# A graph layer on one core: no selected supertile in the first turn, and the count of late edges in six pieces

## The diff under test

Supertile 11 of the first turn is fetched like the others, and the selection begins with the second turn, so its counters of semaphores shift by one turn. The four pieces of `hl_lo` are made in steps 4 to 7 instead of 0 to 3. `count_missed` is cut into six pieces, done at the ends of steps 6 to 11. The loads of the second turn's source indices (`load_picks(1, ...)`) come after the load of its second chunk of edge features.

```diff
         def fetched(it, j):
-            return TILES - PICK_TILES if j == PICK and not (isinstance(it, int) and it == LOOPS) else TILES
+            return TILES - PICK_TILES if j == PICK and picking(it) else TILES
+        def picking(it):
+            return not (isinstance(it, int) and it in (0, LOOPS))
...
             if isinstance(it, int) and it == 0 and j < PICK:
-                return (0, BATCH_AT_0[j - RAW]) if j >= RAW else None
+                return None
...
-            sp.wait_ge(pick0_stored, 16)
-            load_picks(0, 0)
-            load_picks(0, 1)
...
             next_chunk(1, 0)
-            next_picks(1, 0)
             next_chunk(1, 1)
+            sp.wait_ge(picks_stored, 16)
+            load_picks(1, 0)
+            load_picks(1, 1)
             sp.wait_ge(table_stored, 16 * NGRP)
             sp.wait_ge(split_done, RAW)
             sp.dma_start(hl_y[:, :], x_rows).then_inc(x_loaded, 16)
-            next_picks(1, 1)
             next_chunk(1, 2)
...
-            def count_missed():
+            def count_missed(k):
+                if k == 0:
                     # rel < 0, rel >= WIN, and their sum: 1612 columns each
+                elif k <= len(PARTS):
                     # one compare of dst_i and one sum, for part k - 1
+                else:
                     # the total, the matmul that sums it over partitions, two flags
...
-                if raw(it, j):
-                    c0, c1 = PIECES[j]
+                if isinstance(it, int) and it == 0 and RAW <= j < 2 * RAW:
+                    c0, c1 = PIECES[j - RAW]
                     dve.wait_ge(hl_out_act, (NGRP + 1) // 2)
                     dve.tensor_tensor(hl_lo[:, c0:c1], hl_y[:, c0:c1], hl_hi[:, c0:c1],
                                       ALU.subtract).then_inc(split_done, 1)
...
-                if at_first(it, j, BODY) and j == BODY - 1:
-                    count_missed()
+                if at_first(it, j, BODY) and j >= BODY - COUNT_STEPS:
+                    count_missed(j - (BODY - COUNT_STEPS))
```

More of the change, by code:

```diff
@@ L70, in build_gnn_layer @@
     BATCH = [range(NUNIT * i // BODY, NUNIT * (i + 1) // BODY) for i in range(BODY)]
-    BATCH_AT_0 = [range(NUNIT * i // (PICK - RAW), NUNIT * (i + 1) // (PICK - RAW)) for i in range(PICK - RAW)]
     PIECES = [(NBLK * i // RAW * H, NBLK * (i + 1) // RAW * H) for i in range(RAW)]
     assert RAW == CHUNK and RAW < SLOTS and CHUNKS == 3 and PICK == BODY - 1
+    COUNT_STEPS = len(PARTS) + 2
+    assert RAW + COUNT_STEPS < BODY
     WEIGHT_LOADS = 7
@@ L178, in build_gnn_layer @@
         raw_ready = sem("raw_ready")
-        pick0_stored = sem("pick0_stored")
         raw_placed = sem("raw_placed")
@@ L240, in fetched @@
         def fetched(it, j):
-            return TILES - PICK_TILES if j == PICK and not (isinstance(it, int) and it == LOOPS) else TILES
-        PER_TURN = [sum(16 * fetched(0, j) for j in range(BODY) if j % SLOTS == s) for s in range(SLOTS)]
-        def landed(it, j):
-            upto = sum(16 * fetched(0, i) for i in range(j + 1) if i % SLOTS == j % SLOTS)
-            return it * PER_TURN[j % SLOTS] + upto
+            return TILES - PICK_TILES if j == PICK and picking(it) else TILES
+        def picking(it):
+            return not (isinstance(it, int) and it in (0, LOOPS))
+        PER_TURN = [sum(16 * (TILES if j != PICK else TILES - PICK_TILES) for j in range(BODY) if j % SLOTS == s)
+                    for s in range(SLOTS)]
+        def landed(it, j):
+            if isinstance(it, int) and it == 0:
+                return 16 * TILES * (1 + j // SLOTS)
+            upto = sum(16 * (TILES if i != PICK else TILES - PICK_TILES)
+                       for i in range(j + 1) if i % SLOTS == j % SLOTS)
+            first = 16 * PICK_TILES if j % SLOTS == PICK % SLOTS else 0
+            return it * PER_TURN[j % SLOTS] + upto + first
         def rbf_of(j):
@@ L262, in to_come @@
             return TAIL - j if isinstance(it, int) and it == LOOPS else BODY
-        def picking(it):
-            return not (isinstance(it, int) and it == LOOPS)
         def raw(it, j):
@@ L406, in next_picks @@
             def next_picks(it, k):
-                sp.wait_ge(hot_ready, (it - 1) * NUNIT + (NUNIT if k else BATCH[2][0]))
-                sp.wait_ge(picks_stored, 16)
+                sp.wait_ge(hot_ready, (it - 2) * NUNIT + (NUNIT if k else BATCH[2][0]))
                 load_picks(it, k)
             next_chunk(1, 0)
-            next_picks(1, 0)
             next_chunk(1, 1)
+            sp.wait_ge(picks_stored, 16)
+            load_picks(1, 0)
+            load_picks(1, 1)
             sp.wait_ge(table_stored, 16 * NGRP)
@@ L522, in _ @@
             picked = picked_src.rearrange("i (e g) -> i e g", g=PICK_TILES)
-            act.dma_start(picked[0, :, :], picks[0, PICK // CHUNK, :, col:col + PICK_TILES]).then_inc(pick0_stored, 16)
             act.wait_ge(weights_loaded, 16 * WEIGHT_LOADS)
@@ L545, in step @@
                 if j == PICK and picking(it):
-                    act.wait_ge(pick_turned, it + 1)
+                    act.wait_ge(pick_turned, it)
                     act.wait_ge(msg_ready, n - SLOTS + 1)
@@ L556, in step @@
                 if j == PICK - 1 and picking(it):
-                    act.wait_ge(hot_used, it * NUNIT + NUNIT)
+                    act.wait_ge(hot_used, it * NUNIT + PAIRS)
                     act.activation(pick_sb[:, :], pick_ps[:, 0:PICK_COLS], ACT.Copy).then_inc(pick_copied, 1)
@@ L690, in raw_product @@
                 last.then_inc(raw_ready, 1)
+            pe.sem_inc(hot_used, PAIRS)
             def pick_units(it, units):
                 if units[0] == 0:
-                    if at_first(it, 0, 1):
+                    if isinstance(it, int) and it == 1:
                         pe.wait_ge(split_done, RAW)
@@ L698, in pick_units @@
                     else:
-                        pe.wait_ge(pick_placed, it)
+                        pe.wait_ge(pick_placed, it - 1)
                 for u in units:
-                    pe.wait_ge(hot_ready, it * NUNIT + u + 1)
+                    pe.wait_ge(hot_ready, (it - 1) * NUNIT + u + 1)
                     for b in range(*UNITS[u]):
@@ L710, in pick_turn @@
             def pick_turn(it):
-                pe.wait_ge(pick_copied, it + 1)
+                pe.wait_ge(pick_copied, it)
                 cols = pick_sb[:, :].rearrange("h (e g) -> h e g", g=PICK_TILES)
@@ L864, in make_onehot @@
                                   ALU.is_equal).then_inc(done, 1)
-            def count_missed():
[L868 to L873, removed]
+            def count_missed(k):
+                if k == 0:
+                    link(dve.tensor_scalar(missed[:, :], rel[:, :], 0.0, None, ALU.is_lt))
+                    link(dve.scalar_tensor_tensor(out=missed[:, :], in0=rel[:, :], scalar=float(WIN),
+                                                  in1=missed[:, :], op0=ALU.is_ge, op1=ALU.add))
+                    link(dve.tensor_reduce(counts[:, 1:2], missed[:, :], AX.X, ALU.add))
+                elif k <= len(PARTS):
+                    it, _, g1 = PARTS[k - 1]
                     cols = slice((it * BODY + SPLIT_AT) * TILES, NSUP * TILES)
@@ L876, in count_missed @@
                                            ALU.is_lt))
[L877 to L884, removed]
+                    link(dve.tensor_reduce(counts[:, 1 + k:2 + k], below[:, cols], AX.X, ALU.add))
+                else:
+                    dve.tensor_reduce(counts[:, 0:1], counts[:, 1:2 + len(PARTS)], AX.X, ALU.add)\
+                       .then_inc(missed_counted, 1)
+                    dve.wait_ge(missed_summed, 1)
+                    dve.tensor_scalar(any_missed[:, :], count_ps[0:1, 1:2], 0.0, None, ALU.is_gt)\
+                       .then_inc(flag_ready, 1)
+                    dve.tensor_scalar(none_late[:, :], count_ps[0:1, 0:1], 0.0, None, ALU.is_equal)\
+                       .then_inc(flag_ready, 1)
             def pick_hots(it, units):
@@ L891, in pick_hots @@
                     if u in (0, BATCH[2][0]) or u == units[0]:
-                        dve.wait_ge(src_loaded[src_buf(u)], it * 16 + 16)
+                        dve.wait_ge(src_loaded[src_buf(u)], it * 16)
                     if u == NUNIT - 1:
[L894 to L897, removed]
+                        dve.wait_ge(hot_used, (it - 1) * NUNIT + PAIRS)
+                    elif u or not isinstance(it, int) or it > 1:
+                        dve.wait_ge(hot_used, (it - 1) * NUNIT + u + (1 if u >= PAIRS else 0))
                     dve.tensor_tensor(hot_ring[:, hot_place(u):hot_place(u) + b1 - b0, :],
@@ L914, in step @@
                 if picking(it) and j == PICK:
-                    dve.wait_ge(pick_placed, it + 1)
+                    dve.wait_ge(pick_placed, it)
                 dve.tensor_tensor(msg_sb[:, place, :], w_ps[place][:, :], hl_src[:, j % SLOTS, :],
                                   ALU.mult).then_inc(msg_ready, 1)
```

(4 more changed lines are left out.)

## The computation

```python
w = silu(rbf @ We1 + be1) @ We2 + be2          # one row of 128 per edge
m = w * (h[src] @ Wlin)                        # a gather of node rows by src
agg = segment_sum(m, dst, num_segments=6250)   # dst is sorted
out = silu(agg @ Wn1 + bn1) @ Wn2 + bn2
x = layernorm(h + (h + out))
```

## Baseline

| What | Before |
|---|---|
| time, median of 3 runs | 1894.12 us (1894.06 to 1895.49) |
| the profiled execution's own time | 1890.41 us |
| its span | 1888.6 us |
| busy TensorE (PE) / VectorE (DVE) / GpSimd (POOL) | 92% / 75% / 75% |
| PE matmuls of the selected supertiles in the chain that ended last (L704, L706) | 22% + 20% of the span |
| longest wait of VectorE for a fetched supertile, 44 to 130 us | 8.7 us |

### Its profile

How to read it: one execution, slowest core, us unless ns; L and a number is a source line. 1 busy time by engine, 2 the same in 40 slices (tenths; PEclk the granted TensorE clock), 3 DMA queues, 4 the chain that set the end, 5 groups by cost and what they waited for, 6 DMA issues and landing times.

```text
span 1888.6 us, 38817 instructions
## 1 busy us (share of the span) xinstructions
PE 1746.0 (92%) x11915; PEld 1256.1 (67%) x12117; DVE 1407.6 (75%) x2238; ACT 451.5 (24%) x954; POOL 1411.1 (75%) x1488
## 2 busy tenths in 40 slices
PE   7879999999999989999999999989999999999896
PEld 6656767676666667676666666656767666666674
DVE  6777777777777687877777777777777777777773
ACT  4112222222122222222222222223222222222323
POOL 7767777777777777777777777777777777777775
PEclk9889999999999999999999999999999999999998
DMA  7923332332332332333232323323332332333331
GB/s 256 145 69 98 97 97 86 98 98 81 91 96 88 98 108 82 97 92 98 87 98 85 98 82 91 98 86 109 99 96 82 92 96 86 98 92 92 95 93 47
DMA packets 95906, 183.15 MB, mean 97 GB/s; under 512 B 46054, under 2 KB 47340, under 8 KB 95724
## 3 DMA queue, kind: packets, MB, share of 16 engines
q0 software_dynamic: 47360, 97.09, 18.8%
q1 hardware_dynamic: 41904, 81.77, 13.1%
q10 hardware_dynamic: 6588, 3.61, 1.3%
HBM read 175.93 MB, written 6.49 MB: 97 GB/s over the span
## 4 chain that ended last, share of the span: by engine, by line
PE 89%; issue 5%; ACT 2%; DVE 2%; DMA 0%; ACTq 0%; DVEq 0%
PE pick_ps L704 22%; PE w_ps L633 21%; PE pick_ps L706 20%; PE h_ps L644 11%; PE part_ps L662 7%; PE w_ps L631 3%; PE agg_ps L672 3%; PE pick_ps L715 1%; ACT pick_sb L559 1%; PE h_ps L759 1%; DVE stats L950 1%; ACT hl_y L588 0%; DMA bias<-in_bn 0%; DVE hl_y L945 0%; ACT hl_hi L518 0%
## 5 line engine op out<-in xcount | busy, mean ns | idle before, releaser
L458 POOL DMA_INDIRECT hl_src<-hl_table,idx_sb x1464 | 1386.9, 947 | 455.8 <-issue 436.7
L898 DVE TENSOR_TENSOR hot_ring<-src_bc,const_ps 128x1024 fp32r<-128x1024 int32 (+1 forms) x825 | 950.4, 1196 | 2.4 <-issue 0.3
L704 PE MATMUL pick_ps<-hot_ring,hl_hi 128*128 128x512 f32 x1617 | 673.2, 416 | 0.2 <-DVE hot_ring L898 0.2
L706 PE MATMUL pick_ps<-hot_ring,hl_lo 128*128 128x512 f32 x1617 | 636.0, 393 | 0.0
L633 PE MATMUL w_ps<-We_sb,h_sb 128*128 128x128 f32 x3224 | 429.9, 277 | 32.1 <-issue 27.8
L633 PEld LDWEIGHTS w_ps<-We_sb,h_sb 128*128 128x128 f32 x3224 | 432.6, 195 | 11.2
L916 DVE TENSOR_TENSOR msg_sb<-w_ps,hl_src 128x512 f32<-128x512 f32 x403 | 276.2, 685 | 209.0 <-DMA hl_src<-hl_table,idx_sb 173.0
L563 ACT ACTIVATE part_sb<-part_ps 128x128 f32<-128x128 f32 x403 | 111.4, 277 | 1088.0 <-PE part_ps L662 1072.7
L704 PEld LDWEIGHTS pick_ps<-hot_ring,hl_hi 128*128 128x128 f32 x1617 | 306.2, 189 | 60.8 <-DVE hot_ring L898 9.4
L706 PEld LDWEIGHTS pick_ps<-hot_ring,hl_lo 128*128 128x128 f32 x1617 | 305.7, 189 | 52.4
L530 ACT ACTIVATE h_sb<-h_ps,be_sb 128x512 f32<-128x512 f32 x403 | 275.8, 685 | 163.8 <-PE h_ps L644 163.8
(11 more groups left out here) (82 smaller groups left out, 299.3 us busy)
## 6 DMA issues: line engine op xcount, KB each, us to landing
rbf_sb<-in_rbfT SPq DMA_DIRECT2D x101, 512.0 KB
hl_src<-hl_table,idx_sb POOLq DMA_INDIRECT x1464
src_bc<-picked_src SPq DMA_DIRECT2D x66, 256.0 KB, 3.9
xT_sb<-in_xT SPq DMA_DIRECT2D x7, 448.0 KB, 7.0
hl_y<-in_x_rows SPq DMA_DIRECT2D x1, 3136.0 KB, 12.4
hl_table<-hl_y SPq DMA_DIRECT2D x12, 256.0 KB, 8.5
idx_sb<-in_srcT SPq DMA_DIRECT2D x101, 8.0 KB
out<-hl_y ACTq DMA_DIRECT2D x3, 512.0 KB
```

What stands on the lines that cost most here:

```text
L458: pool.indirect_dma_start(hl_src[:, out_slot, t * H:(t + 1) * H], None, table[:, :], bass.IndirectOffsetOnAxis(ap=slot_tile, axis=0)).then ...
L704: pe.matmul(pick_ps[:, 0:PICK_COLS], hl_hi[:, b * H:(b + 1) * H], hot, start=(b == 0), stop=False)
L706: last = pe.matmul(pick_ps[:, 0:PICK_COLS], hl_lo[:, b * H:(b + 1) * H], hot, start=False, stop=(b == NBLK - 1))
L898: dve.tensor_tensor(hot_ring[:, hot_place(u):hot_place(u) + b1 - b0, :], src_bc[:, src_buf(u), :].unsqueeze(1).to_broadcast(shape), node_i ...
```

## On the chip

Run time stayed within half a per cent, down by 0.45%.

| What | Before | After |
|---|---|---|
| time, median of 5 runs each, us | 1894.06 (1890.72 to 1895.49) | 1884.5 (1884.0 to 1887.26) |
| ratio, 95% interval | | 0.9955 [0.9945, 0.9966] |
| span of the profiled execution, us | 1888.6 | 1885.5 |
| busy TensorE / VectorE / GpSimd | 92% / 75% / 75% | 92% / 73% / 75% |

The kernel became faster by 0.45%, 8.5 us by the ratio (6.4 to 10.4); the two medians lie 9.6 us apart. The two profiled executions differ by 3.1 us only: that of before was the shortest of its kernel, that of after the longest (1887.26 us). Why that matters is shown with the first experiment.

What follows compares the result with a forecast made beforehand. The prediction took GpSimd's list of fetches to set the end. Stalls, added fetches and slowdowns by the count summed to -9.9 + 5.0 + 0.5 = -4.4 us, so 1889.7 us, range 1886.5 to 1893.5.

Steps and rivals of the forecast that it cites:

- What bounds the kernel: From the second turn on, how early GpSimd gets through its list of fetches sets the end: 1823.6 of 1888.6 us.
- The cause of the gain: With the matmuls gone from the first turn, multiplications run ahead of the fetches again and all three GpSimd slot waits vanish.
- The price of the four fetches: On GpSimd, four more fetches for supertile 11 at 0.947 + 0.30 us each: 5.0 us longer.
- TensorE's work that went: 98 matmuls leave the first turn, about 24 us of TensorE, but not worth that length.
- The wait for a late fetch in the first turn: The 8.7 us wait in the first turn stays, but delays no fetch.
- The size of the stalls: GpSimd's three waits for a slot, 1.88, 6.54 and 1.50 us, together 9.9 us, were expected to vanish.
- The second price: On GpSimd, the count's smaller compares, which before fell where it was idle, may cost some 0.5 us more.

Runs made afterwards that it cites:

- the first experiment: The kernel before, run unchanged for a second trace of it: 1896.73 us beside 1895.69 of before in the same session, ratio 1.0005.

## Review

### Why the prediction was right in its cause and too small in its size

The prediction was 1889.7 us, 4.4 us less than before; it became 1884.5, with 8.5 us less by the ratio of the runs (6.4 to 10.4).

**What bounds the kernel: right up to the last two turns.** The step was that GpSimd's list of indirect fetches, 1.25 us each, sets the end, although GpSimd is 75% busy and TensorE 92%. Eight more fetches in the first turn, 10.0 us of GpSimd's time, made the kernel 9.6 us longer; 7.1 us more of matmuls in turn 11 made it no longer (ratio to before 0.9963, and 0.9955 without them). The Trainium skill, page "Perfetto Trace Analysis", section "Identifying the Most-Contended Engine", calls occupancy a fair measure of how close GpSimd is to its limit; here the measurement differs, because 0.30 us of issue ahead of every fetch, 437 us in all, stand as idle. The step holds until turn 31: the same matmuls there made the kernel 7 us longer, since the node update in that turn throws TensorE back by 11 us and it can't regain that before the end.

**The cause of the gain: right.** The step was that GpSimd's stalls for a slot vanish, that is its waits until VectorE has multiplied the supertile six places earlier. They did: in the first 140 us 9.6 and 11.1 us in two traces of before (less the fixed gap), none after. That is the main cause of the outcome, and it comes from what left the first turn with the selection: with the count put back in one block, the changed kernel kept its gain (0.9959) and had no stall either. In the kernel before, the multiplication of supertile 12 began 34.0 us behind the end of its last fetch; in the changed kernel it was 10.8 us, and 17.7 us with the count in one block, while the fetches up to the next use of its slot take some 25 us. In the kernel before, spreading the count alone cut the stalls only to 6.05 us, and made it 5.7 us faster (0.997). The two gains are no sum: what the spreading gains, the missing selection gains too. Whether TensorE's 98 matmuls or VectorE's one-hot tiles made the multiplications late was not told apart; the busy time of TensorE fell by 19.7 us (1746.0 to 1726.3) and that of VectorE by 25.8 us (1407.6 to 1381.8).

**The price of the four fetches: right.** 5.0 us were forecast; eight others cost 9.6 us, so 1.2 us each.

**TensorE's work that went: right in its worth, too large in its size.** The forecast called it some 24 us and not worth its length; TensorE's busy time fell by 19.7 us. The fetches set the end in any case: before, TensorE had caught up with them by 420 us, although it was late from the first turns.

**The wait for a late fetch in the first turn: wrong in its size, right in its worth.** It was to stay at 8.7 us; it grew to 19.9 us, and delayed no fetch.

**The size of the stalls: the step that failed.** The term for the stalls was 9.9 us, three waits of one trace with the fixed gap of 0.30 us counted in. Less the gap, and with two small ones, that trace has 9.6 us; in a second trace of the same kernel the same five waits sum to 11.1 us. So the term varies with the execution, and one trace gave it too small. The prediction took the block of counting as a matter of VectorE alone. In fact TensorE stood idle behind it for 9.6 us, because the matmul that sums the counts came next in its order; in that wait its granted clock fell to half, for 10.2 us in the first trace and 13.7 us in the second, and in the second the stalls behind it were longer. That the clock made them longer is not tested. The second price, 0.5 us for more slowdowns by the count, measured -0.1 us: the slowed fetches took 13.36 us more than usual in all after, 13.43 and 13.47 in the two traces of before. With these sizes the sum is -11.1 + 5.0 - 0.1 = -6.2 us, and the fetches' end moved from 1879.12 us in the second trace of before to 1871.76 after, 7.4 us, of which 1.1 us are a quicker pace of the fetches in the execution after. So of the 4.1 us by which the forecast was short, 1.2 lie in the stalls and 0.6 in the slowdowns.

**What stays open** is the rest, some 2 us between the 6.2 us of that sum and the 8.5 us of the ratio, whose interval begins at 6.4. The pace of the fetches varies between executions whatever the change (worth 3 us), and so does the end behind the last fetch (14.1 and 14.9 us before, 13.5 to 14.2 us in four kernels without the selection in the first turn). Whether the kernel before meets the slower pace more often can't be told from two traces of it. That its stalls are often longer than 11.1 us is possible and not shown: the spans of eleven of its executions in one session lie up to 5.8 us apart, those of each of the five kernels with the count spread (five to eleven executions) 3.3 us at most, but none of its longest was traced.

### What to carry to other kernels

An engine that issues one DMA after another can be the limit at 75% busy: add the fixed gap ahead of each issue, and see whether anything else is left of its idle time; then a price is right only if it is counted in that engine's stalls and added items, while work taken from a busier engine may be free. Where two causes make one stall together, test each alone, since either cure may bring most of the gain: here spreading the count alone brought 5.7 us, against 8.5 for the whole change, and needs no added fetch. Work on one engine can halt another through its order: look what stands behind a small instruction that waits for a long block. Before a forecast of a few microseconds, look how much two executions of one kernel differ, and from which of them the profile comes.

### What the runs showed that I had not expected

- The pace of the fetches differs by execution and keeps to it: 1248.5 ns in one trace of before and 1250.65 in another, 1248.4 to 1250.9 over all traces, in each of which it stays within 0.5 ns from 380 us to the end. On 1400 fetches that is 3 us, a third of this gain.
- VectorE waited for the seventh supertile's rows for 19.9 us after (8.7 before), and TensorE stood with it; TensorE's mean granted clock was 0.59 from 48 to 67 us. It stalled no fetch. GpSimd issued that supertile's fetches by 48.2 us and went on without a pause. What delayed their landing was not tried; around them the list of selected indices goes from DRAM to DRAM in small pieces, in the kernel after 4093 packets of 0.07 MB together between 40 and 60 us, and in the kernel before too.
- TensorE regains 3.4 us a turn on GpSimd, a turn of 51.5 us against 54.95. Where turns enough are left, a delay of 11 to 18 us is regained in four to six of them; in turn 31 the added 7.1 us of matmuls cost their full length.
